# First group: the decay mask on GpSimd, the squares of the keys ahead of the query projections

## The diff under test

The product of the decay table with the mask moves from VectorE to GpSimd, in two halves of 8 heads each, between the first two rotation products and the first subtraction of the second group. The rotation waits for the exponents being written instead of for the masked table. The second half of `decays` in the first group waits for the second half of the table. On TensorE the squares of the first group stand ahead of both query projections instead of between them. The remainder of the output weights is formed by VectorE behind the decays of the first group instead of ahead of Newton, and TensorE waits for it ahead of `project` instead of ahead of `project_v`.

```diff
@@ -457,11 +457,18 @@
                 pool.tensor_tensor(a_pow[:, part], a_col.to_broadcast([P, n]), dt_b[:, part], ALU.pow).then_inc(pow_ok, 1)
 
 
+            def masked_decay():
+                pool.wait_ge(base_ok, 2)
+                pool.wait_ge(dec_exp, 1)
+                for h in (0, HC):
+                    heads = decay[:, h:h + HC, :]
+                    pool.tensor_tensor(heads, heads, base[:, 1, :].unsqueeze(1).to_broadcast([P, HC, S]), ALU.mult).then_inc(dec_ok, 1)
+
             def rotate(g):
                 pool.wait_ge(xin_in, 16 * g)
                 if g == 1:
                     pool.wait_ge(csr_ok, 2)
-                    pool.wait_ge(dec_ok, 1)
+                    pool.wait_ge(dec_arg, 1)
                 else:
                     pool.wait_ge(cs_in, 2 * 16 * (g - 1))
                 pool.wait_ge(rot_done, g)
@@ -469,6 +476,8 @@
                 left, right, c, s = xinT[:, 0, :], xinT[:, 1, :], cs_rows[:, 0, :], cs_rows[:, 1, :]
                 pool.tensor_tensor(rotT[:, 0, :], left, c, ALU.mult).then_inc(rot_c, 1)
                 pool.tensor_tensor(rotT[:, 1, :], right, s, ALU.mult).then_inc(rot_c, 1)
+                if g == 1:
+                    masked_decay()
                 pool.wait_ge(rot_c, 4 * g - 2)
                 pool.tensor_tensor(xrotT[:, 0, :], rotT[:, 0, :], rotT[:, 1, :], ALU.subtract).then_inc(rot_half, 1)
                 pool.wait_ge(rot_half, g)
@@ -1018,9 +1027,9 @@
             pe.wait_ge(csr_ok, 2)
             pe.transpose(bank[4][0:2 * NPAIR, 0:P], cs[:, :, :].rearrange("p k n -> p (k n)"), ident[:, :]).then_inc(cs_tr, 1)
             pe.wait_ge(wl_ok, 1)
-            project_x(0, Q_BANK, 0, 0, q_mm)
             squares(0, 0)
             squares(0, 1)
+            project_x(0, Q_BANK, 0, 0, q_mm)
             project_x(0, Q_BANK, 0, 1, q_mm)
 
             for g in range(G):
@@ -1032,7 +1041,7 @@
 
                 scores(g, 0)
                 if g == 0:
-                    pe.wait_ge(wl_ok, 3)
+                    pe.wait_ge(wl_ok, 2)
                 project_v(g)
                 if g:
                     x1_rows(c)
@@ -1082,6 +1091,8 @@
                     values_pair(1, 1)
                     squares(g + 1, 1)
                     project_whole(Q_BANK, 0, 1, q_mm)
+                    if g == 0:
+                        pe.wait_ge(wl_ok, 3)
                     for p in range(PP):
                         project(g, p)
                 else:
@@ -1341,7 +1352,6 @@
             dve.tensor_tensor(decay, steps[:, :].unsqueeze(1).to_broadcast([P, NH, S]), lg[:, 4, :].unsqueeze(2).to_broadcast([P, NH, S]),
                               ALU.mult).then_inc(dec_arg, 1)
             low_weights(1, raw_qkv[:, :, 2 * D:3 * D], wT[:, 2, :, :], wT_lo[:, 2, :, :])
-            low_weights(2, raw_o, woT[:, :, :], woT_lo[:, :, :])
 
 
             def gu_weights(i, c):
@@ -1471,9 +1481,6 @@
                 dve.tensor_reduce(p_max[:, c:c + 1], pooledT[:, :, TG * c:TG * c + TG], AX.XY, ALU.max,
                                   apply_absolute_value=True).then_inc(pl_ok, 1)
 
-            dve.wait_ge(base_ok, 2)
-            dve.wait_ge(dec_exp, 1)
-            dve.tensor_tensor(decay, decay, base[:, 1, :].unsqueeze(1).to_broadcast([P, NH, S]), ALU.mult).then_inc(dec_ok, 1)
             newton(0)
             for g in range(G):
                 c = g - 1
@@ -1484,8 +1491,11 @@
                     dve.wait_ge(zeros, 1)
                 for p in range(PP) if g else (2, 3, 0, 1):
                     scale_v(g, p)
+                if g == 0:
+                    dve.wait_ge(dec_ok, 2)
                 decays(g, 1)
                 if g == 0:
+                    low_weights(2, raw_o, woT[:, :, :], woT_lo[:, :, :])
                     kind_flags()
                     pooling_setup()
                     dve.wait_ge(w1o_mm, 1)
```

## What the kernel has to compute

```python
qkv = (x @ W_qkv.T).reshape(B, L, 3, H, dk)
q, k, v = (qkv[:, :, 0], qkv[:, :, 1], qkv[:, :, 2])
k = _layernorm(k)
gamma = jax.nn.sigmoid(log_gamma).reshape(1, H, 1, 1)
...
def step(S, qkv_t):
    q_t, k_t, v_t = qkv_t
    S = gamma * S + v_t[..., :, None] * k_t[..., None, :]
    y_t = jnp.einsum('bhde,bhe->bhd', S, q_t)
    return (S, y_t)
...
return y @ W_o.T
```

## Where the time went without the edit

| what | before |
|---|---|
| time, median of 3 runs | 294.78 us (294.5 to 296.67) |
| profiled execution, own time | 294.15 us |
| span of the profile | 292.4 us |
| TensorE matmul (PE) busy | 278.6 us, 95% of the span |
| VectorE (DVE) busy | 234.8 us, 80% |
| ScalarE (ACT) busy | 166.3 us, 57% |
| GpSimd (POOL) busy | 146.7 us, 50% |
| chain that ended last, by engine | PE 67%, DVE 14%, ACT 7%, issue 5%, POOL 4%, DMA 1% |

### Its profile

One profiled execution on the slowest core, in us unless ns is written; L12 is line 12 of the kernel. 1 busy time (PEld: TensorE's weight loads), 2 busy tenths in 40 slices (PEclk: granted clock), 3 DMA queues, 4 the chain that ended last, 5 costly groups with the idle time before them and its releaser, 6 DMA issues.

```text
span 292.4 us, 10664 instructions
## 1 busy us (share of the span) xinstructions
PE 278.6 (95%) x4693; PEld 206.2 (71%) x4693; DVE 234.8 (80%) x466; ACT 166.3 (57%) x272; POOL 146.7 (50%) x140
## 2 busy tenths in 40 slices
PE   5999999999999999999999999999999999988894
PEld 5878788689889889888888978987854334433331
DVE  6989987598798677785776764867698999999994
ACT  2882456456457562454355145143669999838980
POOL 6919594951870790493376041003012577843671
PEclk9999999999999999999999999999999999999999
DMA  6970506205303500800720220220005822000337
GB/s 192 314 229 3 146 4 214 80 2 169 124 3 95 198 2 11 280 5 2 213 80 4 74 77 2 61 87 4 3 2 203 299 72 74 0 1 0 144 145 288
DMA packets 19054, 28.58 MB, mean 98 GB/s; under 512 B 1792, under 2 KB 9280, under 8 KB 19008
## 3 DMA queue, kind: packets, MB, share of 16 engines
q1 hardware_dynamic: 19008, 27.90, 28.6%
HBM read 19.48 MB, written 8.42 MB: 95 GB/s over the span
## 4 chain that ended last, share of the span: by engine, by line
PE 67%; DVE 14%; ACT 7%; issue 5%; POOL 4%; DMA 1%; DVEq 0%; ACTq 0%
PE psum L789 16%; PE psum L830 8%; PE psum L814 5%; PE psum L981 5%; PE psum L851 5%; PE psum L1174 4%; PE psum L966 3%; PE psum L890 3%; POOL arena L542 2%; PE psum L972 2%; PE psum L973 2%; PE psum L968 2%; PE psum L967 2%; PE psum L970 2%; ACT silu L770 2%
## 5 line engine op out<-in xcount | busy, mean ns | idle before, releaser
L1368 DVE TENSOR_TENSOR arena<-psum,xq_mem 128x512 f32<-128x512 f32 x64 | 39.7, 683 | 10.6 <-PE psum L814 10.3
L484 POOL TENSOR_TENSOR xT_lo<-arena,xT 128x512 fp32r<-128x512 f32 x14 | 17.6, 1274 | 51.1 <-ACT xT L622 51.1
L607 ACT ACTIVATE arena<-psum,pmask 128x512 f32<-128x512 f32 x32 | 20.2, 684 | 25.2 <-PE psum L973 23.8
L1174 PE MATMUL psum<-xq_mem,guT 128*128 128x512 bf16 x152 | 33.7, 379 | 0.2
L1174 PEld LDWEIGHTS psum<-xq_mem,guT 128*128 128x128 bf16 x152 | 14.4, 98 | 19.1 <-DVE arena L1556 1.2
L830 PEld LDWEIGHTS psum<-arena 64*32 64x32 f32 x2048 | 21.7, 105 | 7.0 <-issue 6.8
L750 ACT ACTIVATE silu<-psum,gu_x 128x1024 f32<-128x1024 f32 (+1 forms) x24 | 24.9, 1045 | 2.4 <-PE psum L1174 1.4
L830 PE MATMUL psum<-arena 64*32 64x64 f32 x2048 | 25.6, 225 | 0.6 <-DVE arena L1368 0.4
L1560 DVE TENSOR_REDUCE h_max<-arena 128x1 f32<-128x1024 f32 (+1 forms) x24 | 25.9, 1122 | 0.2
L622 ACT ACTIVATE xT<-arena 128x512 fp32r<-128x512 f32 x14 | 8.1, 623 | 30.0 <-PE psum L789 24.3
L1385 DVE TENSOR_TENSOR yT_lo<-psum,yT 128x256 fp32r<-128x256 f32 x32 | 12.0, 415 | 11.8 <-ACT yT L616 11.5
(11 more groups left out here) (241 smaller groups left out, 756.4 us busy)
## 6 DMA issues: line engine op xcount, KB each, us to landing
arena<-in_x SPq DMA_DIRECT2D x9, 512.0 KB, 3.9
x_dram<-arena SPq DMA_DIRECT2D x8, 512.0 KB, 4.0
pooled<-x_dram SPq DMA_DIRECT2D x8, 512.0 KB, 4.5
xin<-in_x_t SPq DMA_DIRECT2D x7, 512.0 KB, 4.8
cs_rows<-cs_dram SPq DMA_DIRECT2D x12, 256.0 KB, 5.3
out<-pooled SPq DMA_DIRECT2D x5, 512.0 KB, 2.8
out<-pooled SPq DMA_DIRECT2D x6, 256.0 KB, 3.2
pooled<-in_w_qkv_t SPq DMA_DIRECT2D x3, 256.0 KB, 4.5
```

The source lines that it names most:

```text
L484: pool.tensor_tensor(xT_lo[:, k, :], xrotT[:, k, :], xT[:, k, :].bitcast(F32), ALU.subtract).then_inc(xl_ok, 1)
L607: act.activation(qblk[:, c, odd, :], Q_BANK[c][:, :], ACT.Identity, scale=pmask[:, odd:odd + 1]).then_inc(q_ok, 1)
L1174: mm = pe.matmul(o[:, 512 * half:512 * half + 512], gT[i][:, c, v * P:v * P + P], xq[:, c, TB * n + 512 * half:TB * n + 512 * half + 512], ...
L1368: dve.tensor_tensor(dec[:, c, r, :, :], bank[S_BANK[r]].rearrange("q (n k) -> q n k", n=PP), two_heads, ALU.mult).then_inc(dec_done, 1)
```

## On the chip

Slower: a run takes 0.92% more time than it did.

| what | before | after |
|---|---|---|
| time, median of 5 runs each (for the kernel before, two runs more than above) | 294.50 us | 297.96 us (296.19 to 298.10) |
| ratio after to before, 95% interval | | 1.0092 (1.0065 to 1.012) |
| profiled execution, own time | 294.15 us | 297.36 us |
| span of the profile | 292.4 us | 295.6 us |
| mean granted clock of TensorE in the profile | 0.999 | 0.993 |

The timeline of the kernel after shows that the first part of the plan worked. The columns are those of the earlier trace rows, and the lines answer to them; L465 is the mask product, now on GpSimd.

The account below looks back on a forecast made before the run. Newton on VectorE was taken to set the first decay products; afterwards TensorE has nearly no idle time. Gains of 0.4 plus up to 0.4 us, less small losses, made 0.7 us: 294.1 us predicted, range 293.1 to 295.2.

Parts of the forecast that it names:

- Newton was to be freed: First group, VectorE: with mask product and one weight remainder moved away, Newton steps end near 22.3 instead of about 23.92.
- first decay products: First group, VectorE: the products after Newton begin near 23.45, 0.75 us earlier than 24.19.
- first scores: First group, TensorE: the query projection moves behind the squares, so the scores end about 23.4, 0.2 us later.
- values product: TensorE: it waited 0.44 us for VectorE at 30.54 and begins about 0.4 us earlier.
- rotated rows: GpSimd: rotation can begin near 17.5 instead of 21.10; two mask halves use part, rows come about 1 us earlier.
- The term that was too large: Summed gain: 0.4 us plus up to 0.4, less small losses, 0.7 us, kept as TensorE then has nearly no idle time.
- TensorE's wait ahead of the second group's squares: A 0.4 us wait, attributed to the rotated rows; their earlier arrival may remove most of it, gaining up to 0.4 us.
- The step that failed: Rotated rows about 1 us earlier, so the remainder later on VectorE should not lengthen TensorE's 0.4 us wait.
- The strongest way to a loss: Query copies push scores back 0.5 us more; moved remainder delays flags, lengthening TensorE's wait by 0.7 us: 295.5 us; no separate chance.

## Afterwards

### Why the prediction was wrong

The prediction was 294.1 us with a range from 293.1 to 295.2; 297.96 us was measured, and a small gain had been forecast where a loss came. The forecast gave 0.94 to a time within 1%: a loss of 0.92% still lies in it, but only just and on the other side, which is luck.

**The main cause.** As the change lets GpSimd rotate the second group's input earlier, the third group's rotation began at 33.97 us instead of 34.77 and ran beside VectorE's setup of the pooling. The setup's two products took 1.45 us instead of 0.53 and its cast 1.22 us instead of 0.23, 1.91 us more together, so a small copy behind them came at 36.50 instead of 34.65, 1.85 us later. TensorE, whose next squares need that copy, stood still for 2.15 us. After that its granted clock was 0.50 between 39 and 42 us. With only the copy moved ahead of the setup, the changed kernel took 293.78 us; with only that rotation held until the copy, 294.34 us; with the idle time filled by dummy products, 296.26 us. Between these medians the wait is worth 296.26 - 293.78 = 2.48 us, with whatever the moved copy saves by itself, and the clock drop 297.96 - 296.26 = 1.70 us. The kernel before took 294.50 us beside the changed kernel and 294.41 us beside the three others.

**What held.** Newton was to be freed and the first decay products to begin near 23.45: they began at 23.44. The first scores were expected to end 0.2 us later and ended 0.23 us later (23.38 instead of 23.15). The values product was to start about 0.4 us earlier: it started 0.27 us earlier. The rotated rows were to come about 1 us earlier: they came 0.71 us earlier.

**The term that was too large.** The forecast gain of 0.7 us was 0.4 from the values product and up to 0.4 from TensorE's wait ahead of the second group's squares. The second was a wait of the weight loads alone: in the kernel before the products show no gap there. With the copy moved ahead of the setup the squares began 0.39 us earlier than in the kernel before (34.60 instead of 34.99), and 0.27 us of this the product ahead of them already had (34.33 instead of 34.60), which leaves 0.12 us. With the third rotation held until the copy, and VectorE's order as the change has it, the kernel took 294.34 us beside 294.41, no gain clear of noise. With the copy moved it is 0.63 us under the kernel before; but that move is no part of the change, and how much of the 0.63 us it gives by itself was not run.

**The step that failed.** The prediction said that, as the rotated rows come about 1 us earlier, the remainder put later on VectorE "should not lengthen the 0.4 us that TensorE waits for it", and may remove most of it. The wait of the weight loads grew from 0.4 to 2.6 us, and not through the remainder: that was done at 30.79 us, and a product first read it at 44.40. TensorE waited for the copy at the end of VectorE's flags and setup. What failed is that the earlier rotation was counted as a gain only, without asking what the next rotation would run beside. The second group's rotation ended at 28.23 instead of 28.94, so the load of the third group's cosines went out 0.71 us earlier, and the third rotation began 0.80 us earlier. The slack was 0.03 us: in the kernel before, the cast ended at 34.74 and GpSimd began at 34.77.

**What the profile before had shown.** A VectorE product of only six columns took 1.20 us beside a GpSimd product and ended 0.03 us after it; the same product took 0.17 us in the kernel after, where it met a boundary. A duration far out of proportion to the size is a wait that no list of waits shows. A second sign stood on the way to the copy itself. In the kernel before the two casts of the flags took 1.92 us and ended at 32.23, beside the end of a GpSimd product at 32.19. With that kernel changed only in that the second group's rotation does not wait for the masked table, they ran while GpSimd was idle and took 0.35 us. The kernel before:

```profile
29.68 2.51 POOL L484 TENSOR_TENSOR xT_lo<-arena,xT 128x512 fp32r<-128x512 f32 x2 [0.74 <-ACT xT L622]
...
30.31 1.92 DVE L1391 CAST kind<-kind_i 64x32 f32<-64x32 int32 x2
```

With the rotation moved ahead:

```profile
28.08 2.50 POOL L484 TENSOR_TENSOR xT_lo<-arena,xT 128x512 fp32r<-128x512 f32 x2 [0.74 <-ACT xT L622]
...
31.66 0.35 DVE L1391 CAST kind<-kind_i 64x32 f32<-64x32 int32 x2
```

The Trainium skill, in "SBUF — State Buffer", section "Who interferes with whom", says that copies, casts and products with a scalar on VectorE can, depending on their operands, take the port pair that it shares with GpSimd, and that whoever comes second is blocked for the whole instruction of the other. The traces agree: 0.23 us became 1.22 us for the cast, ending 0.09 us after GpSimd's product. That it is this port pair, no run here isolates; the runs show the collision and its cost. The same section says that a VectorE reduction does not contend. The traces agree as far as they go: a reduction of 128x1536 took 1.74 us in both kernels, and also with the copy moved or the rotation held, though it began from 0.36 to 0.94 us into a GpSimd product; no run here has it without GpSimd beside it.

**The rival that was named.** The strongest way to a loss was given as later query copies and a moved remainder that delays the flags, at 295.5 us. Neither happened: the first scores ended 0.23 us later, as forecast, the flags' cast ended at 32.16 instead of 32.23, and with the remainder left in its new place both repaired kernels lose nothing. That side of the forecast named a loss, but not the mechanism that made it.

### What to carry to other kernels

When a change makes an engine earlier, follow it to its next work, and ask which instructions of the others that work will now run beside. For GpSimd, look for copies, casts and products with a scalar on VectorE in the new stretch, and for what stands behind them in VectorE's order; a short result that TensorE waits for belongs ahead of setup that nobody needs yet. The idle 2.15 us of TensorE were paid twice here, once as idle time and once at half clock.

### What the runs showed of the hardware that was not expected

- GpSimd also slows VectorE products that read two tensors of SBUF, and is slowed by them. With the kernel before changed only in that the second group's rotation does not wait for the masked table, VectorE's remainder took 1.78 us instead of 0.68 and its mask product 2.29 instead of 1.22, while GpSimd's products took 1.73 and 2.13 us where undisturbed ones took 1.29. They took turns: behind the end of a GpSimd product at 19.47 the ends of remainder, GpSimd product, mask product and GpSimd product follow 0.55, 1.14, 1.08 and 1.13 us apart, each a little less than that product takes undisturbed. Products of VectorE that read one operand from PSUM showed nothing of this: four decay products took 2.48 us at 24.19 in the kernel before, at 23.44 in the kernel after and at 25.55 with that rotation alone moved ahead, each time beside a different part of GpSimd's rotation.
- The clock fell after the 2.15 us of idle time, but not at once: the stretch from 34 to 37 us, which holds the idle time, shows 1.00, that from 37 to 39 us 0.95, and only from 39 to 42 us 0.50. With the wait filled by dummy products it was 1.00 throughout in the profiled execution.
